# Writing out the batch loop, two value matmuls for the 65-key tile, and a context split in six pieces

## What was changed

The loop over batches is gone: all eight batches are written out, in both stages and on every engine. The 65-key tile becomes a full tile of 128 rows: its 63 spare rows hold the first 63 of its keys once more. DMAs put cn_lo of these 63 keys into the spare rows of cn_hi, so that one matmul with p_hi makes two products. The other two key rows of cn_lo go behind cn_hi's 65 in a new tile cn_end, and in each pair a DMA copies the two matching rows of p_hi behind the 65 rows of p_lo; a second matmul over 67 rows ends the tile. GpSimd splits the context in six pieces (three tiles, then two at a time), one piece in each of pairs 1 to 6 of a batch, and in the self stage one in each of pairs 4 to 9.

```diff
         def pairs(eng, st, body):
-            def batch(b, bs, last):
+            for b in range(B):
                 for hp in range(NP_):
-                    body(Pair(b, bs, hp, NP_), last)
-            batch(0, 0, False)
-            with eng.Fori(0, (B - 2) // 2) as i:
-                for k in range(2):
-                    batch(i * 2 + (1 + k), 1 + k, False)
-            batch(B - 1, B - 1, True)
+                    body(Pair(b, b, hp, NP_), b == B - 1)
...
+        TWICE = P - sh.CLAST
+        LEFT = sh.CLAST - TWICE
+        SPLITS = [range(0, 3)] + [range(n, n + 2) for n in range(3, CT, 2)]
...
+            sp.dma_start(craw[sh.CLAST:P, CT - 1, :], src[full:full + TWICE, :]).then_inc(ctx_in, 16)
...
+        def load_end(sp, b, kp):
+            sp.wait_ge(S["cross"]["vlo_done"], (b + 1) * len(SPLITS))
+            high, low, end = (t.bitcast(F32) for t in (cn_hi[:, kp, CT - 1, :], cn_lo[:, kp, CT - 1, :], cn_end[:, kp, :]))
+            sp.dma_start(end[0:sh.CLAST], high[0:sh.CLAST]).then_inc(end_in, 16)
+            sp.dma_start(end[sh.CLAST:sh.CLAST + LEFT], low[TWICE:sh.CLAST]).then_inc(end_in, 16)
+            sp.dma_start(high[sh.CLAST:P], low[sh.CLAST:P]).then_inc(end_in, 16)
...
+                if st is CROSS:
+                    if pr.hp == NP_ - 1 and not last:
+                        load_end(sp, pr.b + 1, (pr.bs + 1) % 2)
+                    k = st.slot(pr.hp, CT - 1)
+                    sp.wait_ge(s["exp_done"], (pr.g + 1) * CT)
+                    sp.dma_start(p_lo[sh.CLAST:sh.CLAST + LEFT, k, :].bitcast(F32),
+                                 p_hi[TWICE:sh.CLAST, k, :].bitcast(F32)).then_inc(s["prow_in"], 16)
                 nxt = pr.next(st.ahead, last)
                 if nxt:
                     row(nxt)
...
-        def split_context(pool, b, kp):
...
+        def split_context(pool, b, kp, n):
+            s, tiles = S["cross"], slice(SPLITS[n][0], SPLITS[n][-1] + 1)
+            k = b * len(SPLITS) + n
+            pool.wait_ge(ctx_in, (b + 1) * 48)
+            pool.wait_ge(s["vlo_done"], k)
...
-                    if st is CROSS and needs_prep(st, pr, last):
-                        if not (isinstance(pr.b, int) and pr.b == 0):
-                            pool.wait_ge(s["pv_done"], pr.b * (NP_ * CT))
-                        split_context(pool, pr.b + 1, (pr.bs + 1) % 2)
+                    if st is CROSS and not last and 1 <= pr.hp <= len(SPLITS):
+                        pool.wait_ge(s["pv_done"], pr.b * (NP_ * CT))
+                        split_context(pool, pr.b + 1, (pr.bs + 1) % 2, pr.hp - 1)
...
+                    if st is CROSS and t == CT - 1:
+                        if pr.hp == 0:
+                            pe.wait_ge(end_in, 48 * (pr.b + 1))
+                        mm(dst, cn_hi[:, kp, t, 0:DC + 1], p_hi[:, k, :], start=False, stop=False)
+                        pe.wait_ge(s["plo_done"], (pr.g + 1) * CT)
+                        pe.wait_ge(s["prow_in"], 16 * (pr.g + 1))
+                        n = sh.CLAST + LEFT
+                        mm(dst, cn_end[0:n, kp, 0:DC + 1], p_lo[0:n, k, :], start=False, stop=True).then_inc(s["pv_done"], 1)
+                        return
```

More of the change, by code:

```diff
@@ L78, with __init__ @@
 class Stage:
-    def __init__(self, name, nt, krows, drows, qrows, ahead, nq, mx_groups, ring):
+    def __init__(self, name, nt, krows, last_rows, drows, qrows, ahead, nq, mx_groups, ring):
         self.name = name
@@ L84, in __init__ @@
         self.krows = krows
+        self.lrows = [P] * (nt - 1) + [last_rows]
         self.drows = drows
@@ L130, in build @@
     assert MX0[-1] + MXW[-1] == sh.SK + sh.SK % 2
-    SELF = Stage("self", QT, [P] * QT, P, P, 4, 4, 2, [0, 1, 2, 0, 1, 2, 0, 1])
-    CROSS = Stage("cross", CT, [P] * (CT - 1) + [sh.CLAST], DC + 1, DC, 2, 4, 16,
+    SELF = Stage("self", QT, [P] * QT, P, P, P, 4, 4, 2, [0, 1, 2, 0, 1, 2, 0, 1])
+    CROSS = Stage("cross", CT, [P] * CT, sh.CLAST, DC + 1, DC, 2, 4, 16,
                   [t % NSB for t in range(CT)] + [(t + 1) % NSB for t in range(CT)])
@@ L180, in build @@
         cn_lo = sb("cn_lo", [P, 2, CT, DC + 2], F32R)
+        cn_end = sb("cn_end", [P, 2, DC + 2], F32R)
         q_hi = sb("q_hi", [P, 4, W], F32R)
@@ L227, in build @@
                              "b_made", "b_copied"))
+        end_in = sem("end_in")
         wff_ready, wff_hi, wff_lo = sem("wff_ready"), sem("wff_hi"), sem("wff_lo")
@@ L235, in build @@
                 "out_read", "half_added", "pair_added", "batch_added", "zhi_done", "zlo_done", "chi_done", "vhi_done",
-                "vlo_done", "ctx_ready", "ctx_read") + LN}
+                "vlo_done", "prow_in", "ctx_ready", "ctx_read") + LN}
         for st in STAGES:
@@ L380, in by_act @@
             return fill in ACT_FILLS
+        TWICE = P - sh.CLAST
+        LEFT = sh.CLAST - TWICE
+        SPLITS = [range(0, 3)] + [range(n, n + 2) for n in range(3, CT, 2)]
         def width(n):
-            return (len(CGROUPS[n]) - 1) * P + (sh.CLAST if n == len(CGROUPS) - 1 else P)
+            return len(CGROUPS[n]) * P
         def heads(t, half, odd, c):
@@ L451, in body @@
                 if st is CROSS and pr.hp == 0 and not last:
-                    sp.wait_ge(s["vlo_done"], 2 * pr.b + 2)
+                    sp.wait_ge(s["vlo_done"], (pr.b + 1) * len(SPLITS))
                     sp.wait_ge(s["ctx_ready"], (pr.b + 1) * 4)
                     load_context(sp, pr.b + 1)
+                if st is CROSS:
[5 more added lines that the diff above has]
+                                 p_hi[TWICE:sh.CLAST, k, :].bitcast(F32)).then_inc(s["prow_in"], 16)
                 nxt = pr.next(st.ahead, last)
@@ L458, in body @@
                     row(nxt)
+            if st is CROSS:
+                load_end(sp, 0, 0)
             for pr in ahead_pairs(st):
@@ L492, in _ @@
             sp.wait_ge(stored, 4 * 16)
-        def split_context(pool, b, kp):
[L496 to L508, removed]
+        def split_context(pool, b, kp, n):
[3 more added lines that the diff above has]
+            pool.wait_ge(s["vlo_done"], k)
+            nc.gpsimd.tensor_tensor(out=cn_hi[:, kp, tiles, 0:DC], in0=craw[:, tiles, :],
+                                    in1=zeros[:, tiles, 0:1].to_broadcast([P, len(SPLITS[n]), DC]),
+                                    op=ALU.add).then_inc(s["vhi_done"], 1)
+            pool.wait_ge(s["vhi_done"], k + 1)
+            nc.gpsimd.tensor_tensor(out=cn_lo[:, kp, tiles, 0:DC], in0=craw[:, tiles, :],
+                                    in1=cn_hi[:, kp, tiles, 0:DC].bitcast(F32), op=ALU.subtract).then_inc(s["vlo_done"], 1)
         @block.gpsimd
@@ L524, in body @@
                 def body(pr, last):
-                    if st is SELF and isinstance(pr.g, int) and pr.g == 4:
-                        split_context(pool, 0, 0)
-                    if st is CROSS and needs_prep(st, pr, last):
-                        if not (isinstance(pr.b, int) and pr.b == 0):
-                            pool.wait_ge(s["pv_done"], pr.b * (NP_ * CT))
-                        split_context(pool, pr.b + 1, (pr.bs + 1) % 2)
+                    if st is SELF and 4 <= pr.g < 4 + len(SPLITS):
+                        split_context(pool, 0, 0, pr.g - 4)
+                    if st is CROSS and not last and 1 <= pr.hp <= len(SPLITS):
+                        pool.wait_ge(s["pv_done"], pr.b * (NP_ * CT))
+                        split_context(pool, pr.b + 1, (pr.bs + 1) % 2, pr.hp - 1)
                     if not last and pr.hp == 0:
@@ L785, in context_group @@
                                     in1=ct_hi[0:DC, kp, cols].bitcast(F32), op=ALU.subtract)
-                if n == len(CGROUPS) - 1:
-                    i = v.tensor_copy(ct_hi[0:DC, kp, sh.SK:sh.SK + 1], bank[0:DC, width(n) - 1:width(n)])
                 i.then_inc(s["ctx_read"], 1)
@@ L952, in low_part @@
                 def low_part(pr, t):
-                    k, kr = st.slot(pr.hp, t), st.krows[t]
+                    k, kr = st.slot(pr.hp, t), st.lrows[t]
                     dve.wait_ge(s["exp_done"], pr.g * st.nt + t + 1)
@@ L1111, in context_group @@
                 if n == 0:
-                    pe.wait_ge(ctx_in, (b + 1) * 32)
+                    pe.wait_ge(ctx_in, (b + 1) * 48)
                 else:
@@ L1321, in values @@
                     kp, k, kr = pr.bs % 2, st.slot(pr.hp, t), st.krows[t]
+                    dst = u_ps[0:st.drows, :]
                     if t == 0:
@@ L1325, in values @@
                         if st is CROSS and pr.hp == 0:
-                            pe.wait_ge(s["vlo_done"], 2 * pr.b + 2)
+                            pe.wait_ge(s["vlo_done"], (pr.b + 1) * len(SPLITS))
                     pe.wait_ge(s["exp_done"], pr.g * st.nt + t + 1)
+                    if st is CROSS and t == CT - 1:
[7 more added lines that the diff above has]
+                        return
                     if st is SELF:
@@ L1331, in values @@
```

(1 more changed line is left out.)

## What the kernel has to compute

```python
h = _layernorm(x, g1, b1);  x = _attention(h, h, wq1, wk1, wv1, wo1, bo1) + x
h = _layernorm(x, g2, b2);  x = _attention(h, cond, wq2, wk2, wv2, wo2, bo2) + x
h = _layernorm(x, g3, b3)
a, gate = jnp.split(h @ w_ff1 + b_ff1, 2, axis=-1)
return a * gelu(gate) @ w_ff2 + b_ff2 + x
```

## Where the time went without the edit

| what | value |
|---|---|
| median of 3 executions | 1899.62 us (1899.14 to 1899.81) |
| profiled execution, own time | 1894.28 us |
| its span | 1892.5 us |
| TensorE matmul busy | 1860.3 us (98%), 9436 matmuls |
| TensorE weight loads busy | 1515.1 us (80%) |
| VectorE busy | 1473.6 us (78%) |
| ScalarE busy | 1324.5 us (70%) |
| GpSimd busy | 287.3 us (15%) |
| granted TensorE clock | 1.00 |

### Profiler output for the unedited kernel

The page is one execution under the profiler, slowest core; times in us unless marked ns, Lnnn a source line. Parts: engine busy times, 40 slices in busy tenths (PEclk is TensorE's granted clock), DMA queues, the critical chain, the costliest instruction groups (busy, mean ns, idle before and its releaser), DMA issues.

```text
span 1892.5 us, 32407 instructions
## 1 busy us (share of the span) xinstructions
PE 1860.3 (98%) x9436; PEld 1515.1 (80%) x9436; DVE 1473.6 (78%) x2902; ACT 1324.5 (70%) x2784; POOL 287.3 (15%) x327
## 2 busy tenths in 40 slices
PE   7999999999999999999999999999999999999998
PEld 6888888778778777777777788777787877778777
DVE  5777777778878787878787878787878787877765
ACT  3788888666676667666667666766776676767773
POOL 1433333210100010001000100010001000101011
PEclk9999999999999999999999999999999999999999
DMA  4000000010000000000000000000000000000000
GB/s 124 1 2 1 0 0 1 1 30 1 1 14 1 1 1 14 1 1 1 15 1 1 1 14 1 1 1 15 1 1 1 14 1 1 1 1 1 1 1 23
DMA packets 97006, 14.17 MB, mean 7 GB/s; under 512 B 88976, under 2 KB 96016, under 8 KB 96848
## 3 DMA queue, kind: packets, MB, share of 16 engines
q1 hardware_dynamic: 94240, 11.90, 4.3%
q10 hardware_dynamic: 2608, 0.34, 0.2%
HBM read 10.89 MB, written 1.05 MB: 6 GB/s over the span
## 4 chain that ended last, share of the span: by engine, by line
PE 94%; DVE 3%; issue 2%; DMA 1%; ACT 0%; SPq 0%; POOL 0%; DVEq 0%; ACTq 0%
PE bank L1316 12%; PE bank L1317 11%; PE bank L1333 11%; PE bank L1318 11%; PE bank L1336 11%; PE bank L1334 11%; PE bank L1289 10%; PE bank L1249 6%; PE bank L1104 2%; PE bank L1105 2%; PE bank L1106 2%; PE bank L1285 2%; DVE p_lo L956 1%; DVE mxp L937 1%; PE bank L1480 1%
## 5 line engine op out<-in xcount | busy, mean ns | idle before, releaser
L679 ACT ACTIVATE p<-bank 128x512 f32<-128x512 f32 (+1 forms) x960 | 581.4, 606 | 273.2 <-PE bank L1318 273.0
L937 DVE TENSOR_REDUCE mxp<-bank 128x1 f32<-128x400 f32 (+1 forms) x1024 | 562.1, 571 | 192.7 <-PE bank L1289 175.0
L956 DVE TENSOR_TENSOR p_lo<-p,p_hi 128x512 fp32r<-128x512 f32 (+1 forms) x960 | 692.3, 721 | 20.2 <-ACT p_hi L680 12.8
L680 ACT ACTIVATE p_hi<-bank 128x512 fp32r<-128x512 f32 (+1 forms) x960 | 580.9, 605 | 0.0
L1316 PE MATMUL bank<-q_hi,ct_hi 97*128 97x512 f32 (+1 forms) x832 | 332.1, 399 | 6.1 <-ACT p_hi L680 4.7
L1333 PE MATMUL bank<-p_hi,cn_hi 128*97 128x512 f32 (+1 forms) x832 | 337.8, 406 | 0.0
L1317 PE MATMUL bank<-q_lo,ct_hi 96*128 96x512 f32 (+1 forms) x832 | 331.0, 398 | 0.0
L1318 PE MATMUL bank<-q_hi,ct_lo 96*128 96x512 f32 (+1 forms) x832 | 328.8, 395 | 0.0
L1336 PE MATMUL bank<-p_lo,cn_hi 128*97 128x512 f32 (+1 forms) x832 | 327.8, 394 | 0.4 <-DVE p_lo L956 0.4
L1334 PE MATMUL bank<-p_hi,cn_lo 128*97 128x512 f32 (+1 forms) x832 | 327.4, 393 | 0.0
L1289 PE MATMUL bank<-ct_hi,q_hi 96*128 96x400 f32 (+1 forms) x1024 | 311.3, 346 | 7.3 <-DVE mxp L937 7.0
(11 more groups left out here) (114 smaller groups left out, 1932.9 us busy)
## 6 DMA issues: line engine op xcount, KB each, us to landing
q_hi<-negm SPq DMA_DIRECT2D x512, 0.5 KB, 2.0
craw<-in_ctx SPq DMA_DIRECT2D x8, 576.0 KB
raw<-in_L_xattn_wq SPq DMA_DIRECT2D x2, 512.0 KB, 4.5
wo<-in_L_xattn_wo SPq DMA_DIRECT2D x2, 512.0 KB, 8.7
out<-xs SPq DMA_DIRECT2D x4, 256.0 KB, 2.3
xs<-in_x SPq DMA_DIRECT2D x1, 896.0 KB, 14.8
raw<-in_L_xattn_wk SPq DMA_DIRECT2D x1, 512.0 KB, 6.6
raw<-in_L_xattn_wv SPq DMA_DIRECT2D x1, 512.0 KB, 7.9
```

The costliest lines, as they stand in the source:

```text
L679: nc.scalar.activation(p_32[0:kr, k, :], s_ps[bank][0:kr, :], ACT.Exp, scale=SCALE)
L680: nc.scalar.activation(p_hi[0:kr, k, :], s_ps[bank][0:kr, :], ACT.Exp, scale=SCALE).then_inc(s["exp_done"], 1)
L937: v.tensor_reduce(mxp[:, k, n // 4, n % 4:n % 4 + 1], mx[n % len(mx)][:, 0:MXW[n % 4]], AX.X, ALU.max).then_inc(s["mx_read"], 1)
L956: v.tensor_tensor(out=p_lo[0:kr, k, :], in0=p_32[0:kr, k, :], in1=p_hi[0:kr, k, :].bitcast(F32), op=ALU.subtract).then_inc(s["plo_done"], 1)
```

## Expected

TensorE was taken to set the pace in the cross-attention stage; 14.7 (matmuls) + 5.6 (split) + 4.7 (loop) = 25.0 us, so 1899.6 - 25.0 = 1874.6 us, between 1866 and 1884 us eight times in ten.

## Measured

The kernel now needs 1.7% less time.

The changed kernel takes 1867.24 us (median of 4 executions, 1865.91 to 1867.39) against 1899.58 us, a ratio of 0.9828 with a 95% interval of 0.9811 to 0.9845: 32.3 us less. The profiled executions differ by 28.4 us (1865.91 against 1894.28), their spans by 28.8 us. The median of the kernel before is 5.3 us above its profiled execution, that of the changed kernel 1.3 us above its own.

A forecast was written before the change was run, and what follows sets the result against it.

The forecast's parts named there:

- the value matmul that each of the 64 pairs of the cross stage no longer has: Cross stage, 65-key tile: dropping one 512-column matmul per pair saves about 0.23 us each, 64 x 0.23 = 14.7 us.
- counting nothing for the rows: 65-key tile: the matmul that stays gets 128 rows instead of 65 at the same 512 columns, at no cost.
- The copy of two rows: Cross-stage pairs: the new row copy lands 2.0 us after issue, about 2.2 us to spare, and adds nothing.
- The feared stop of 0.8 us in each pair: Row copy takes 3.0 us, issued 2.0 us late: 51 us over 64 pairs, about 1926 us; chance of slower 0.05.
- The split of the context in six pieces: GpSimd's split in the cross stage: shorter pieces remove about 5.6 us of TensorE's 7.0 us of waits for the maxima.
- The failed step: GpSimd's split: its cost was taken as the nine listed TensorE waits, 7.0 us, of which about 5.6 us should go.
- The reason given for the split: GpSimd's split slows p_lo to 1.78 us from 0.72; pieces a sixth as long, in pairs with room, remove about 5.6 us.
- The loop: Cross-stage loop: TensorE's two waits for the exponential where a turn ends, 4.7 us, go when written out.

## Review

### Why the prediction was right, with terms that were too small

The changed kernel was forecast at 1874.6 us, 25.0 us less, and took 1867.24, 32.3 us less. All three parts of the change took time away, as forecast; two of their terms were too small, one term was missing, and the kernel before's median held a loss that its profile did not show.

The main cause, and the largest part, is the value matmul that each of the 64 pairs of the cross stage no longer has, on an engine that is busy 98% of the span. It was put at 0.23 us each, 14.7 us in all, from the distance of two starts. With the three matmuls put back alone the kernel took 1882.19 us, 14.95 us more. The matmul that stayed, now over 128 rows, and the other over 67 rows still start 0.23 us apart, so counting nothing for the rows was right.

The copy of two rows was held to land in time. It did: it goes out 4.2 us before its matmul, which starts 0.23 us behind the one ahead. The feared stop of 0.8 us in each pair, which would have given 1926 us, did not come.

The split of the context in six pieces was put at 5.6 us, the waits for the maxima that the profile listed, about 0.8 us in each of seven batches. In the two traces the pair in question got shorter by 25.51 - 24.09 = 1.42 us, where a steady pair got shorter by 0.29: 1.1 us a batch, 7.7 us. With the split put back at once the kernel took 1876.07 us, 8.8 us more. The failed step is reading a stop's cost off the wait column. TensorE's matmuls of the kernel before at one such stop, and ahead of it the same two instructions without a stop:

```profile
865.24 0.35 PE L1289 MATMUL bank<-ct_hi,q_hi 96*128 96x400 f32 x1
865.43 0.60 PE L1117 MATMUL bank<-ident,craw 128*96 128x128 f32 x4
...
868.81 0.40 PE L1318 MATMUL bank<-q_hi,ct_lo 96*128 96x512 f32 x1
870.01 0.45 PE L1289 MATMUL bank<-ct_hi,q_hi 96*128 96x402 f32 x1 [0.81 <-DVE mxp L937]
870.30 0.60 PE L1117 MATMUL bank<-ident,craw 128*96 128x128 f32 x4
```

A matmul's listed duration is 0.40 us though the next usually starts 0.23 us later, so the first 0.17 us of a stop hide behind that end, and the first matmul after the stop hands on after 0.29 us instead of 0.19. That is 0.27 us a stop: 0.81 us listed, about 1.1 lost. The Trainium skill's Perfetto Trace Analysis, in Summary: the profiler window per engine type, says that a matmul's end in the trace is an estimate; durations of 0.40 us at distances of 0.23 us agree.

The reason given for the split, that its pieces are short and go to pairs with room, was only half right. Put at once into pair 3 of a batch, away from the context's transposes, it made the kernel 13.2 us slower, more than in its old place: room alone does not help a long split. VectorE's p_lo takes 0.68 us undisturbed; one that starts while a long split instruction runs is held until that ends, and ends 0.55 us after it. Beside the pieces, of 0.5 to 1.1 us, no p_lo of the cross stage takes more than 1.05 us; beside the split at once one takes up to 1.87 us in the kernel before and up to 2.66 us in pair 3. Whether six pieces in one pair would do as well as one in each of six was not tried. The Trainium skill's GPSIMD Engine Reference, in Specifications, says that GpSimd shares its interfaces to the on-chip memory with VectorE, and contends with VectorE's instructions that read two inputs from there. The trace agrees: p_lo reads two such tiles and is held, while the maxima's reduction, which reads one accumulator bank, keeps its 0.56 us beside the same split.

The loop was put at 4.7 us, the two waits listed. By the pairs' periods (the time from one pair's output matmuls to the next's) the two turns cost 2.6 us each, 5.2 us: the listed waits were short by about 0.25 us a stop here too. Written out alone, with nothing else changed, the batches saved 7.5 us by the medians (4.7 to 10.4 by the interval of the ratio), and 3.5 us between the profiled executions.

The difference between these two figures goes with TensorE's clock. All terms of the forecast were read from one execution of the kernel before, 1894.28 us at a granted clock of 1.00, and taken from a median of 1899.6. Of the 22 executions of that kernel beside the experiments, the four at 1.00 took 1894.0 to 1894.8 us, the three at 0.998 1895.4 to 1897.5 and the fifteen at 0.996 or 0.997 1898.45 to 1902.2; the changed kernel's four stood at 0.999. So most executions of the kernel before held some 4 to 8 us that its profile did not show, and the medians of the two kernels differ by 4.0 us more than their profiled executions. The four executions with the loop alone written out stood at 0.998 or 0.999. Where in the executions of the kernel before the clock fell is not on record. That it fell at the turns is likely but not shown: in another run of the loop, with only tiles shifted, it went to 0.50 (1.2 GHz) for about 3 us behind the stop of both turns, and a turn's pair took 26.56 us instead of 25.35.

The missing term is the place of the tiles in memory. The change allocates a small new tile ahead of q_hi, and so moves q_hi, q_lo, the p tiles and all behind them by 784 bytes in each partition. Over the 56 periods from the fifth output group of the cross stage on, the second score matmul of a tile then starts 0.2335 us behind the first instead of 0.2364, and the third 0.2329 behind the second instead of 0.2358 (means over 726 to 728 distances in each trace). Over 13 tiles these two make 0.075 us, and a steady pair gets about 0.06 us shorter, 3.8 us over 64 pairs. Two runs show it with no instruction changed: the same shift in the kernel before took steady pairs from 22.75 to 22.69 us, and the tile put behind all others in the changed kernel took them from 22.46 to 22.53. Which of the moved tiles matters was not tried.

Together, over the 62 periods from the first to the last but one output group of the cross stage in the two profiled executions, which went from 1436.5 to 1405.5 us: 14.4 (62 matmuls at 0.233) + 7.7 (split) + 5.2 (turns) + 3.7 (shift) = 31.0 us. Some 2.5 us were given back ahead of that: at the start of the cross stage a copy of a row of maxima landed later, TensorE waited 1.47 us instead of 0.50, and then the granted clock was 0.50 from 359.1 to 362.4 us. The new copies are not the reason, for the run with three matmuls, which has none, loses as much there. What the forecast left out, the shift (3.7 us), the hidden part of the stops (2.6) and what the median held beyond the profile (4.0), comes to some 10 us; what came back at the start of the stage, left out too, offset part of it, so that 1867.24 us lies just inside the range of 1866 to 1884 us.

### What to carry to other kernels

On an engine that never rests, count the distance between starts and compare the periods of a repeating unit; the listed waits understate each stop, here by about 0.27 us. Take a profile's terms from the time of the profiled execution, and look at the granted clock of the others before setting them against a median. A GpSimd instruction beside VectorE work can hold a VectorE instruction until it ends, so cut it into pieces that VectorE's lead can absorb; moved as a whole, it did harm in either place tried. A new tile in memory can change the pace of instructions that nobody touched, so run a change once more with its allocations alone.

### What the runs showed of the hardware that was not expected

- Moving the score and probability tiles by 784 bytes in each partition changed the steady pair by 0.06 to 0.07 us (22.75 to 22.69 us in the one kernel, 22.46 to 22.53 us back in the other), some 0.3%.
- A turn of the loop stopped TensorE for 2.6 us beyond its usual pace, and where the granted clock fell behind the stop, the turn cost 3.9 us. A stop of about the same length left the clock at 1.00 in one execution and was followed by about 3 us at 0.50 in another.
- VectorE's p_lo lasted up to 2.66 us beside a GpSimd instruction of 2.99 us, against 0.68 us alone: each p_lo that started while a split instruction of over 2 us ran ended 0.54 to 0.56 us after it, 42 times of 42 in three runs.
- Executions of one and the same kernel ran from 1894.0 us at a mean granted clock of 1.00 to 1902.2 us at 0.996.
